# A wait of the expert stage's scatter-adds moved in front of the gathers

### What is the reference?

```python
xg = jnp.zeros((E * C + 1, d)).at[safe_loc].set(x2[tok])[:E * C].reshape(E, C, d)   # E=64, C=128, d=256
h = silu(einsum('ecd,edf->ecf', xg, w_gate)) * einsum('ecd,edf->ecf', xg, w_up)    # f=128
y = einsum('ecf,efd->ecd', h, w_down).reshape(E * C, d)
y_tok = y[loc] * flat_w[:, None]
out = jnp.zeros((T, d)).at[tok].add(y_tok)
```

### Which lines change?

In a gather, the waits for `turned` and `yw_ready` and the semaphore-only instruction go. The order in the loop gives both: before gather e+5, GpSimd has already waited for `yw_ready` of expert e-1, which is later than expert e-3, the last user of that buffer, and results of `yw` come after the transposes. The wait for scatter e-2's landing now stands before gather e+5, where it was between gather e+5 and scatter e. The semaphore-only instruction before the scatter remains only for the last five experts, which have no gather before the scatter; the wait for `yw_ready` then comes after it.

```diff
             def gather(e):
 
-                k = e % U
-                if e >= U:
-                    pool.wait_ge(turned, e - U + 1)
-                    pool.wait_ge(yw_ready, e - U + 1)
-                    waits_here(pool, passed)
-                pool.indirect_dma_start(out=xg[:, k], out_offset=None, in_=d["tokens"],
+                pool.indirect_dma_start(out=xg[:, e % U], out_offset=None, in_=d["tokens"],
                                         in_offset=bass.IndirectOffsetOnAxis(ap=ids[:, e:e + 1], axis=0),
-                                        bounds_check=last_row, oob_is_err=True).then_inc(gathered[k], 16)
-
+                                        bounds_check=last_row, oob_is_err=True).then_inc(gathered[e % U], 16)
+
+            assert 1 < AHEAD < U
             for e in range(AHEAD):
                 gather(e)
             for e in range(E):
+
+
+                if e >= 2:
+                    pool.wait_ge(added[e % 2], e // 2 * 16)
                 if e + AHEAD < E:
                     gather(e + AHEAD)
+                elif e >= 2:
+                    waits_here(pool, passed)
                 pool.wait_ge(yw_ready, e + 1)
-
-                if e >= 2:
-                    pool.wait_ge(added[e % 2], e // 2 * 16)
-                waits_here(pool, passed)
                 pool.indirect_dma_start(out=d[f"sum{e % 2}"],
```

### What does the profiler show before the change?

One profiled execution on the slowest core, in us unless ns is written; L12 is line 12 of the kernel. 1 busy time (PEld: TensorE's weight loads), 2 busy tenths in 40 slices (PEclk: granted clock), 3 DMA queues, 4 the chain that ended last, 5 costly groups with the idle time before them and its releaser, 6 DMA issues. The chain is left out here.

```text
span 3474.6 us, 80854 instructions
## 1 busy us (share of the span) xinstructions
PE 3214.9 (93%) x22266; PEld 3079.0 (89%) x22266; DVE 2463.2 (71%) x6777; ACT 2073.0 (60%) x4099; POOL 1419.8 (41%) x1087
## 2 busy tenths in 40 slices
PE   8999999999999999999999999999999996875464
PEld 6899999999999999999999999999999995774353
DVE  6577777777777777777777777777777773676211
ACT  6666666666666666666666666666666662221232
POOL 4454444444444444444444444444444431110585
PEclk9999999999999999999999999999999998987787
DMA  5322222222222222222222222222222227330688
GB/s 196 132 78 77 77 81 78 81 77 77 77 78 77 77 77 77 77 77 77 82 78 80 78 77 77 77 78 77 77 77 77 77 80 167 69 80 15 172 208 201
DMA packets 246636, 316.69 MB, mean 91 GB/s; under 512 B 96432, under 2 KB 197424, under 8 KB 246576
## 3 DMA queue, kind: packets, MB, share of 16 engines
q1 hardware_dynamic: 225856, 246.21, 22.7%
q10 hardware_dynamic: 8432, 50.86, 4.2%
q0 software_dynamic: 12288, 18.88, 2.9%
HBM read 263.59 MB, written 52.28 MB: 91 GB/s over the span
## 5 line engine op out<-in xcount | busy, mean ns | idle before, releaser
L667 POOL TENSOR_TENSOR attn_kT_lo<-attn_kT_raw,attn_kT_hi 128x416 fp32r<-128x416 f32 (+1 forms) x512 | 497.6, 972 | 936.8 <-DVE attn_kT_hi L811 936.8
L900 DVE TENSOR_TENSOR attn_pT<-attn_pT 128x512 fp32r<-128x512 f32 (+1 forms) x896 | 575.8, 643 | 124.4 <-ACT attn_pT L784 111.7
L1020 PE MATMUL attn_o_ps<-attn_pT,attn_v_hi 128*128 128x256 f32 (+1 forms) x3328 | 642.5, 284 | 7.5 <-DVE attn_pT L900 1.8
L883 DVE CUSTOM_DVE_ANT_0 attn_probs<-attn_s,attn_row_b 128x416 f32<-128x416 f32 (+1 forms) x1024 | 570.3, 566 | 56.2 <-PE attn_s L989 55.5
L735 ACT ACTIVATE attn_probs<-attn_probs,attn_shift,attn_rqb 128x801 f32<-128x801 f32 (+1 forms) x512 | 537.9, 1051 | 76.9 <-DVE attn_shift L926 76.9
L1020 PEld LDWEIGHTS attn_o_ps<-attn_pT,attn_v_hi 128*128 128x128 f32 (+1 forms) x3328 | 549.6, 188 | 33.2 <-DVE attn_pT L900 24.3
L784 ACT ACTIVATE attn_pT<-attn_pT 128x512 fp32r<-128x512 f32 (+1 forms) x896 | 500.4, 558 | 123.2 <-PE attn_pT L1003 122.9
L847 DVE TENSOR_TENSOR attn_v_lo<-attn_v,attn_v_hi 128x512 fp32r<-128x512 f32 (+1 forms) x448 | 291.8, 651 | 374.7 <-ACT attn_v_hi L759 374.7
L1003 PE MATMUL attn_pT<-handed_ident,attn_probs 128*128 128x128 f32 (+1 forms) x3328 | 512.8, 273 | 2.6 <-ACT attn_probs L735 0.7
L759 ACT ACTIVATE attn_v_hi<-attn_v 128x512 fp32r<-128x512 f32 (+1 forms) x448 | 254.0, 567 | 392.6 <-PE attn_v L967 332.0
L1020 PE MATMUL attn_o_ps<-attn_pT,attn_v_lo 128*128 128x256 f32 (+1 forms) x1664 | 464.1, 279 | 0.0
(11 more groups left out here) (196 smaller groups left out, 6224.2 us busy)
## 6 DMA issues: line engine op xcount, KB each, us to landing
attn_row_b<-scratch_rows SPq DMA_DIRECT2D x128, 544.0 KB, 3.8
attn_row_b<-scratch_rows SPq DMA_DIRECT2D x128, 416.0 KB, 3.6
kept_c_raw<-ctxT ACTq DMA_DIRECT2D x31, 1602.0 KB, 7.9
scratch_qT<-query_qw SPq DMA_DIRECT2D x16, 1024.0 KB, 4.4
attn_q_raw<-scratch_qT SPq DMA_DIRECT2D x32, 512.0 KB, 3.3
scratch_oT<-attn_oT SPq DMA_DIRECT2D x128, 128.0 KB, 1.8
rec_oT<-scratch_oT SPq DMA_DIRECT2D x32, 512.0 KB, 6.3
scratch_rows<-attn_factors_T SPq DMA_DIRECT2D x520, 1.9 KB, 1.3
```

The costliest lines, as they stand in the source:

```text
L667: pool.tensor_tensor(kT_lo[:, h % 2, a:z], kT_raw[:, g % 2, 0:z - a], kT_hi[:, h % 2, a:z], ALU.subtract).then_inc(kT_lo_ready, 1)
L883: dve.tensor_tensor_reduce(out=probs[:, h % 2, q, a:z], in0=s_bank(n)[:, 0:z - a], in1=krb[:, a:z], scale=1.0, scalar=LOWEST, op0=ALU.mult ...
L900: dve.tensor_tensor(pT[:rows, bank, 0:n, 1], pT_ps[bank][:rows, 0:n], pT[:rows, bank, 0:n, 0], ALU.subtract).then_inc(pT_lo_ready, 1)
L1020: last = pe.matmul(o_ps[:], v[:n, hh // 2, t, head], pT[:n, bank, i, low], start=t == 0 and n3 == 0, stop=t == NT - 1 and n3 == 2)
```

### What were the times without the change?

| what | value |
|---|---|
| median time of 3 runs (lowest, highest) | 3473.71 us (3472.55, 3475.07) |
| the profiled execution's own time | 3476.36 us |
| its span | 3474.6 us |
| POOL (GpSimd) busy over the span | 1419.8 us, 41% |
| PE busy over the span | 3214.9 us, 93% |
| last chain of waits: scatter-add DMA, gather DMA | 4%, 1% of the span |

### What did the forecast say?

GpSimd was taken to bound the stage at 6.52 us per pair. About 4 us lost to the moved wait, less 0.6 us gained, added 3.4 us to 3473.7: predicted 3477 us, range 3472 to 3487.

### Did it help?

The kernel needs nearly the same time, 0.21% more.

The changed kernel takes 3480.09 us (median of 20 runs, 3473.64 to 3487.24); the kernel before, timed beside it, 3473.3 us (20 runs, 3469.21 to 3478.95). The ratio is 1.0021, 95% interval 1.0015 to 1.0028: slower by 0.21%, 6.8 us by the medians.

The account below looks back on a forecast made before the run.

Parts of the forecast that it names:

- a change within 0.2%: Whole kernel: time stays within 0.2% of before, chance 0.64; faster by over 0.2% had 0.05, slower 0.31.
- GpSimd bounds the stage: In the changed stage GpSimd alternates gather and scatter-add: 3.26 us per expert, 6.52 us per pair.
- The wait loses one gather and one gap of slack: Wait for scatter e-2, now before the gather, comes 1.37 us earlier, leaving 5.15 of 6.52 us for landing.
- A pair of experts costs the median landing of 4.9 us: Loop of a pair becomes 6.57 to 6.77 us, 0.05 to 0.25 over 6.52; 1.5 to 7 us over 29 pairs.
- the slower pace would shorten landings: In the changed stage, slower pace relieves the transfers and shortens scatter landings a little; 4 us lost was taken.
- The net forecast of 3.4 us: Whole kernel: 4 us lost by the moved wait, less 0.6 us gained, on 3473.7 us.
- Waking takes 0.3 to 0.5 us: Time GpSimd needs after a scatter's landing until it runs, put at 0.3 to 0.5 us from the tail.
- Nothing comes of dropping semaphore-only instructions: Dropped waits and semaphore-only instructions in GpSimd's loop: at most 0.01 us for each of 59 experts, 0.6 us.
- The strongest way to the other side: Wake-up of 0.9 us makes a pair 7.17 us: 19 us lost over 29 pairs, 3493 us; no separate chance given.

### Why the prediction came out as it did

The kernel became slower by 6.8 us (3473.3 to 3480.09 us, ratio 1.0021, interval 1.0015 to 1.0028) because the wait for scatter e-2's landing now stands in front of gather e+5. The landings that share the DMA engines with loads of expert weights come too late for it. With the wait put back behind the gather and all else of the change kept, the ratio was 0.9999. With the wait in its new place but the weight loads of 56 experts left out, no gather waited, and the kernel took as long as the old order without those loads (ratios 0.9993 and 0.9992).

The forecast was 3477 us, range 3472 to 3487, with a change within 0.2% as the likeliest case; 0.21% is just outside that case and inside the range. Direction and place were right. That the size came near is in part luck, as the steps show.

- *GpSimd bounds the stage, at 3.26 us per expert.* Held. An undisturbed pair of gather and scatter-add still takes 1.06 + 0.30 + 1.58 + 0.31 us, and without the weight loads the 63 steps from first to last scatter-add, of which the last five have no gather, took 200.0 us.
- *The wait loses one gather and one gap of slack, 1.37 us, so that 5.15 us are left from the start of scatter e-2, less a time for waking.* Held. A waking time of 0.26 us leaves 4.89 us; 21 of the changed kernel's 64 landings took longer, and 19 gathers were late.
- *A pair of experts costs the median landing of 4.9 us, plus 0.3 to 0.5 us for waking, plus 1.37 us, which is 0.05 to 0.25 us too much for each of 29 pairs.* This is the term that was mis-sized, by using a median. The 4.9 us are the median of the even experts alone, as the trace of before has no other landings. In the changed kernel half of all landings took 3.6 to 3.9 us and 21 took 5.0 to 6.4. With the median of all (4.1 us in the steady part) the sum gives no loss; with that of the even ones (4.95 us) and the measured 0.26 us it gives 6.58 us, 0.06 us over, under 2 us for 29 pairs. The loss is made by the long landings: 19 gathers lost 0.03 to 1.39 us each, 12.4 us in the profiled execution, where the sum had a little in every pair. That the slower pace would shorten landings did not show either (even experts 4.95 us, before 4.9). The net forecast of 3.4 us is half of the measured 6.8 us for that reason.
- *Waking takes 0.3 to 0.5 us, by the tail of the kernel before.* The tail does not say that. There the scatter-add of expert 60 started at 3443.72 us, and its own landing is this:

```profile
L1803 POOL DMA_INDIRECT scratch_sum<-moe_yw,routed_slot_ids x1: 1547/1547/1547, 3443.7 to 3443.7; - x1
...
DMA to landing us min/median/max: 3.9/3.9/3.9
```

  It landed at 3443.72 + 3.9 = 3447.62 us, and the scatter-add of expert 62, behind a semaphore-only instruction, started at 3448.36 us, 0.74 us later (to 0.05 us). So the trace of before did show what a late wait costs behind such an instruction.
- *Nothing comes of dropping semaphore-only instructions.* True only while no wait is late. The forecast took it from the equal gaps of 0.30 us with and without them, where nothing was late. Behind a late landing it is otherwise. With the wait moved and the semaphore-only instruction kept, late gathers started 0.79 to 0.91 us after the landing in 20 of the 22 cases whose landing the trace has (of the other two, the one at 0.31 us was an early gather that has no such instruction); in the changed kernel it was 0.22 to 0.31 us in 18 of 19. With the wait moved and all else kept, the kernel was 0.47% slower than before; with the semaphore-only instruction put back into the changed kernel, 0.52%; the changed kernel itself 0.21%. So the change has two parts of opposite sign: the moved wait costs about 16 us, and the dropped instruction gives part of it back, since it stood between a late landing and the gather. How much is known roughly. Put back into the changed kernel, the instruction cost 0.52% less 0.21%, 11 us; dropped from the kernel with the wait moved, it gained 0.47% less 0.35%, 4 us, which is within the noise; in the profiles, from first gather to end of span, it is 5.1 and 6.9 us.
- *The strongest way to the other side: waking in 0.9 us, 19 us lost.* This is near to what happens with the instruction left in (0.8 to 0.9 us; 16 and 19 us lost). The change takes that instruction out of the gathers in the same edit. The estimate of 0.3 to 0.5 us for waking came near the 0.26 us that hold without it, but from a tail that shows 0.7 to 0.8 us and by no reason that the prediction names: two errors, the waking misread and the dropped instruction put at nothing, offset each other. That is luck.

Which landing is too long can be worked out from the traces, and it comes out. With the wait in its old place and a semaphore-only instruction behind it, 6.52 less 0.8 us are left, 5.7 us: in the kernel with the wait put back the shortest landing that held up a scatter-add took 5.7 us. With the wait moved and the instruction kept, 5.15 less 0.8 us are left, 4.3 us: the shortest that held up a gather took 4.3 us. With the instruction dropped, 4.9 us are left: the shortest took 5.0 us.

That part of the landing is due to the weight loads fits the Trainium skill, "DMA: Bandwidth & Descriptors", section "Queues, rings and completion order", by which each DMA engine takes turns between the queues that have work for it, packet by packet. The trace agrees as far as that goes: 27 scatter-adds that started near a group of loads landed after 4.4 to 6.4 us, and without the loads all 52 of the steady part after 3.6 to 3.9 us. The turns themselves no run here shows.

That a late wait is cheaper on the DMA instruction itself fits "Perfetto Trace Analysis" of the Trainium skill, section "DMA Instruction — SWDGE (GPSIMD)": such an instruction is decoded and put into a wait queue before its semaphores are satisfied, and the sequencer goes on. A wait carried by an instruction of the sequencer itself holds up the decoding of all behind it, by section "Sequencer-only Instruction (DRAIN, etc)" of that page of the Trainium skill. The traces agree with the order, 0.26 against about 0.8 us. The 0.57 us between them are seen once more where nothing is late: with the wait moved alone, GpSimd's queue ran two sequencer instructions with one scatter-add between them (start, us, what):

```profile
3335.12 0.02 POOLq L30
3335.13 0.57 issue
3335.70 0.02 POOLq L1787
```

So the queue may spend 0.57 us on every indirect DMA, which would cost time only behind a late wait, as otherwise the DMA before it is still running. That is a reading of the rows, and no run isolates it.

### What carries over to other kernels?

A wait that is moved in front of another instruction loses that instruction's whole time, and the gap behind it, as slack. Compare what is left with the longest times to landing and sum up what exceeds it, for a median hides a second group of long ones that comes from sharing; look, too, at how many of the instructions the median was taken from.

Put a wait that may be late on the instruction that needs it, with nothing but waits that are long satisfied between them: a semaphore-only instruction is free as long as it never waits, and here it cost 0.55 us each time it did. What a late wait costs is read where a wait of the kernel before is late, if only in its tail.

An edit that bundles both has to be taken apart before it is judged: here putting the wait back took the whole loss away, and what was left was worth nothing by itself.

### What did the runs show of the hardware?

- A semaphore-only instruction of GpSimd's queue that waits for a DMA's landing runs 0.02 us after it, but the indirect DMA behind it starts only 0.76 to 0.91 us after the landing; an indirect DMA that waits itself starts after 0.22 to 0.31 us. If nothing is late, both follow the instruction before them after 0.30 to 0.31 us. (Landing times are given to 0.1 us, so such differences are good to 0.05 us.) One late gather in each of the two kernels with the instruction took 2.0 us from landing to start, one in the changed kernel 0.42; it is the gather of expert 59 in all three, and this is not explained.
- A scatter-add of 128 rows of 1 KB into HBM landed 3.6 to 3.9 us after its start, gathers beside it, in the steady part without weight loads, and after up to 6.4 us when three loads of 256 KB were issued at about the same time.
- The weight loads also go with a lower clock of TensorE. Busy times of one stretch (PE, PEld, DVE, ACT, POOL, then the granted clock, DMA share and GB/s) of the changed kernel, and under it of the same without the loads:

```profile
3260.00:3420.00 160.00, 98.27 (x552) 79.86 (x552) 26.24 (x90) 50.51 (x137) 121.79 (x93) 0.85 0.83 200
```

```profile
3260.00:3420.00 160.00, 88.67 (x593) 69.13 (x592) 28.52 (x98) 55.45 (x147) 130.01 (x99) 0.99 0.53 91
```

The granted clock was 0.85 of full speed with them, a mix of its two levels (1.2 and 2.4 GHz), and 0.99 without, nearly all at the upper one; TensorE was busy for 98 and 89 of the 160 us. GpSimd set the pace of the stage in both. Why the clock differs was not tested.
